# First score maxima folded from ScalarE copies, and residual products fed from a biased input: a decoder kernel on one core

## What was changed

- First maxima (class First, both cross attentions): the tiles are split into copied and direct ones, interleaved in TensorE's order. In layer 0 ScalarE copies all three chunks of 10 tiles to 16-bit rows (30 copies) and VectorE reduces the 9 chunks of the other 3 tiles from PSUM; in layer 1 it is 5 tiles (15 copies) and 2 tiles (6 chunks). VectorE then folds each group of up to four copied tiles in half three times (1444 to 724 to 364 to 184 columns) and reduces the rest. Its program has all direct reads ahead of all folds. In layer 0 the copied rows lie in the second key buffer and a score buffer.
- The input plus bias of norms 2, 4, 5 and 7 is made by VectorE into Z, and the residual is one product for each half. Norms 4 and 7 issue it within the last steps of the attention.
- Layer 0's value bias and the Fourier matrix are made in key tiles 3, 5 and 7 of the last batch. The centring of the output weights moves behind the first batch. The product of the Fourier bias moves behind the variance product of norm 2.
- The queries are split and stored in two parts, those of the first batch first; the row of ones of the second key buffer is loaded later, and the first batch waits for its own alone.
- Layer 1's value product runs ahead of the attention, in other banks, and its copy precedes the first maxima on ScalarE. The first maxima there no longer wait for the low part of the queries.

```diff
+        def dve_biased(x, bias):
+            nc.vector.tensor_scalar(Z, x, bias, None, ALU.add).then_inc(z_made, 1)
+        def pe_residual(k, n, halves=(0, 1)):
+            if n > 0:
+                nc.tensor.wait_ge(z_made, n)
+            for j in halves:
+                nc.tensor.matmul(PS[:, ln_bank(k) + j, 0:HT], wts["centring"], half(X[0] if k == 1 else Z, j), start=True, stop=False, skip_group_check=True)
...
+        class First:
+            def __init__(self, name, spare, groups, tiles, tile_rows, mx, mxc, scored):
+                folded = sum(v.shape[1] for v in groups)
+                self.tiles, self.folded, self.rows, self.MX, self.MXC, self.scored = tiles, folded, tile_rows, mx, mxc, scored
+                kinds = ([(t, c) for t in range(folded) for c in range(3)], [(t, c) for t in range(folded, tiles) for c in range(3)])
+                order = sorted(((k + 0.5) / len(units), kind, k) for kind, units in enumerate(kinds) for k in range(len(units)))
+                self.units = [(kind, k, *kinds[kind][k]) for _, kind, k in order]
+                self.place = {(kind, k): i for i, (_, kind, k) in enumerate(order)}
+                self.direct = kinds[1]
+                self.copied, self.read, self.once, self.twice, self.thrice, self.done = (
+                    sem(f"{name}_{n}") for n in ("copied", "read", "folded_once", "folded_twice", "folded_thrice", "maximum"))
+                self.groups = groups
+                self.WHOLE = groups
+                widths = (724, 364, 184)
+                at, self.PARTS = 0, []
+                for w in widths:
+                    self.PARTS.append(spare[:, at:at + 2 * w].bitcast(BF16).rearrange("p (t s) -> p t s", t=4))
+                    at += 2 * w
+            def bank(self, kind, k):
+                return k % 3 if kind == 0 else 3 + k % 2
+            def pe(self, kind, k, t, c, queries, keys):
+                at, n = KC[c]
+                m = self.rows(t)
+                if kind == 0 and k >= 3:
+                    nc.tensor.wait_ge(self.copied, k - 2)
+                if kind == 1 and k >= 2:
+                    nc.tensor.wait_ge(self.read, k - 1)
+                nc.tensor.matmul(PS[0:m, self.bank(kind, k), 0:n], queries[:, t * 128:t * 128 + m], keys[:, at:at + n], start=True, stop=True).then_inc(self.scored, 1)
+            def act(self):
+                k = 0
+                for rows in self.WHOLE:
+                    for t in range(rows.shape[1]):
+                        for c in range(3):
+                            at, n = KC[c]
+                            nc.scalar.wait_ge(self.scored, self.place[0, k] + 1)
+                            nc.scalar.activation(rows[:, t, at:at + n], PS[:, self.bank(0, k), 0:n], ACT.Copy).then_inc(self.copied, 1)
+                            k += 1
+            def dve_direct(self, k):
+                t, c = self.direct[k]
+                m = self.rows(t)
+                nc.vector.wait_ge(self.scored, self.place[1, k] + 1)
+                nc.vector.tensor_reduce(self.MX[0:m, t, c:c + 1], PS[0:m, self.bank(1, k), 0:KC[c][1]], X_AXIS, ALU.max).then_inc(self.read, 1)
+            def dve_fold(self, g):
+                rows = self.WHOLE[g]
+                n, first = rows.shape[1], sum(v.shape[1] for v in self.WHOLE[:g])
+                once, twice, thrice = (v[:, 0:n, :] for v in self.PARTS)
+                nc.vector.wait_ge(self.copied, 3 * (first + n))
+                if g >= 1:
+                    nc.vector.wait_ge(self.twice, g)
+                nc.vector.tensor_tensor(once, rows[:, :, 0:724], rows[:, :, 720:1444], ALU.max).then_inc(self.once, 1)
+                nc.vector.wait_ge(self.once, g + 1)
+                if g >= 1:
+                    nc.vector.wait_ge(self.thrice, g)
+                nc.vector.tensor_tensor(twice, once[:, :, 0:364], once[:, :, 360:724], ALU.max).then_inc(self.twice, 1)
+                nc.vector.wait_ge(self.twice, g + 1)
+                if g >= 1:
+                    nc.vector.wait_ge(self.done, g + 1)
+                nc.vector.tensor_tensor(thrice, twice[:, :, 0:184], twice[:, :, 180:364], ALU.max).then_inc(self.thrice, 1)
+                nc.vector.wait_ge(self.thrice, g + 1)
+                nc.vector.tensor_reduce(self.MXC[:, first:first + n], thrice, X_AXIS, ALU.max, negate=True).then_inc(self.done, 1)
+            def dve(self, read):
+                for k in range(len(self.direct)):
+                    self.dve_direct(k)
+                nc.vector.wait_ge(self.read, len(self.direct))
+                nc.vector.tensor_reduce(self.MXC[:, self.folded:self.tiles], self.MX[:, self.folded:self.tiles, :], X_AXIS, ALU.max, negate=True).then_inc(self.done, 1)
+                for g in range(len(self.groups)):
+                    self.dve_fold(g)
+                nc.vector.wait_ge(self.done, len(self.groups) + 1)
+                nc.vector.sem_inc(read, 3 * self.tiles)
+        def tile_rows(t):
+            return 128 if t < TILES - 1 else TLAST
...
+        FIRST = First("first0", spare, [KST[1][:, 0:4, :], KST[1][:, 4:8, :], PT[0][:, 0:S].bitcast(BF16).rearrange("p (t s) -> p t s", t=2)], TILES, tile_rows, MX, MXC, mx_mm)
...
-            for unit in range(MAXU):
-                pe_max(unit, 0, 0, True)
+            nc.tensor.wait_ge(kh_ld[0], 16)
+            nc.tensor.wait_ge(qm_ready, 1)
+            for unit in FIRST.units:
+                FIRST.pe(*unit, QM[0], KH[0])
             pe_mt(0)
-            pe_centred(nc.tensor, "l0_wo")
-            for i in range(4):
-                m = nc.tensor.matmul(PS[:, 6, 0:1], wts["l0_wo"][:, i, :], wts["l0_bv"][:, i:i + 1], start=(i == 0), stop=(i == 3))
-            m.then_inc(bo_mm, 1)
-            nc.tensor.wait_ge(ones_ld, 32)
-            nc.tensor.wait_ge(bo_ready, 1)
+            nc.tensor.wait_ge(ones_ld[0], 16)
...
+            def value_bias():
+                pe_centred(nc.tensor, "l0_wo")
+                for i in range(4):
+                    m = nc.tensor.matmul(PS[:, SPARE_BANKS[0], 0:1], wts["l0_wo"][:, i, :], wts["l0_bv"][:, i:i + 1], start=(i == 0), stop=(i == 3))
+                m.then_inc(bo_mm, 1)
...
                     if more and kt == M_AT:
                         pe_mt(b + 1)
+                    if not more and kt == 3:
+                        value_bias()
+                    if not more and kt == 5:
+                        pe_fourier_waves()
+                    if not more and kt == 7:
+                        pe_fourier_matrix()
...
             denominators(B - 1)
-            pe_residual(2, X[1], BO2)
-            pe_fourier_matrix()
+            pe_residual(2, 1)
...
-        def act_half(unit, bank, m, n, scored, read, halves, ready):
-            nc.scalar.wait_ge(scored, unit + 1)
-            if unit >= 4:
-                nc.scalar.wait_ge(read, unit - 1)
-            nc.scalar.activation(halves[unit % 4][0:m, 0:n // 2], PS[0:m, bank, n // 2:n], ACT.Copy).then_inc(ready, 1)
-        def dve_running(unit, bank, m, n, ready, halves, run, read, slot, group, dst, copied):
-            g = unit // group
-            nc.vector.wait_ge(ready, unit + 1)
-            if slot == 0 and g >= 2:
-                nc.vector.wait_ge(copied, g - 1)
-            nc.vector.tensor_tensor_scan(run[g % 2][0:m, slot, 256 - n // 2:256], PS[0:m, bank, 0:n // 2], halves[unit % 4][0:m, 0:n // 2],
-                                         -3.0e38, ALU.max, ALU.max).then_inc(read, 1)
-            if slot == group - 1:
-                nc.vector.wait_ge(read, unit + 3)
-                nc.vector.tensor_reduce(dst, run[g % 2][0:m, :, 255], X_AXIS, ALU.max, negate=True).then_inc(copied, 1)
-        def tile_rows(unit):
-            return 128 if unit // 3 < TILES - 1 else TLAST
...
+                    nc.vector.wait_ge(bo_mm, 1)
+                    nc.vector.tensor_scalar(BO2, PS[:, SPARE_BANKS[0], 0:1], wts["l0_bo"][:, 0:1], None, ALU.add).then_inc(bo_ready, 1)
+                    nc.vector.wait_ge(bo_ready, 1)
+                    dve_biased(X[1], BO2)
+                    dve_fourier_matrix()
...
                         scores((i + 2) // q.R, par, r, i + 2)
+                    else:
+                        nc.tensor.wait_ge(s["subtracted"], q.before("subtracted") + i + 3)
+                        pe_residual(q.norm, q.z_count, (par,))
...
+        FIRST5 = First("first5", spare, [spare[:, at:at + n * S // 2].bitcast(BF16).rearrange("p (t s) -> p t s", t=n) for at, n in ((2560, 3), (4726, 2))], TILES5, rows5, MX5, MXC5, mx5_mm)
...
-                pe_max5(unit, 0, 0, True)
-            pe_product5(1)
-            nc.tensor.wait_ge(g_ev, 2)
+            nc.tensor.wait_ge(cth_ready, 3)
+            nc.tensor.wait_ge(qh_ready, 1)
+            for unit in FIRST5.units:
+                if unit[:2] == (1, 1):
+                    nc.tensor.wait_ge(g_ev, 2)
+                FIRST5.pe(*unit, QH5[0], CTH[0])
+            nc.tensor.wait_ge(ql_ready, 1)
             pe_shift5(0)
...
```

(98 more changed lines are left out.)

23 lines of the change are left out of this document (12 added, 11 removed).

## The computation

```python
def _layernorm(x, axis=-1, eps=1e-05): ...
# layer 0
x = LN(x + mamba(x))                  # norm 1
x = LN(x + cross_attention0(x, ctx))  # norm 2: 16 heads of 8, out = softmax(q k^T / sqrt(8)) v Wo + bo
x = LN(x + fourier_mix(x))            # norm 3: real(ifft(fft(x) * w_freq)) + bias
# layer 1
x = LN(x + grouped_attention(x))      # norm 4: 16 query heads, 4 key heads
x = LN(x + cross_attention1(x, ctx))  # norm 5: 8 heads of 64, out @ Wo + bo
x = LN(x)                             # norm 6, inner norm of the experts' block
x = LN(2 * x + experts_attention(x))  # norm 7: four expert slices, each with its own bias
```

## The kernel as it stood

| | |
|---|---|
| timed, median of 3 | 1025.11 us (1024.33 to 1027.86) |
| profiled execution, its own time | 1022.43 us |
| its span | 1020.6 us |
| mean granted TensorE clock | 0.961 |
| TensorE busy | 932.6 us (91%) |
| VectorE busy | 687.5 us (67%) |
| ScalarE busy | 589.7 us (58%) |
| GpSimd busy | 419.4 us (41%) |
| layer 0, first maxima: first product, first scan, turning of the result | 247.48, 248.52, 272.96 us |
| layer 0, first score product of the first batch | 279.28 us |
| layer 1, first maxima: first product, first scan, product for the shift | 621.72, 622.72, 638.53 us |
| output products of norms 2, 4 and 7 start | 516.13, 608.53, 1011.10 us |

### One profiled run, no edit

The page is one execution under the profiler, slowest core; times in us unless marked ns, Lnnn a source line. Parts: engine busy times, 40 slices in busy tenths (PEclk is TensorE's granted clock), DMA queues, the critical chain, the costliest instruction groups (busy, mean ns, idle before and its releaser), DMA issues.

```text
span 1020.6 us, 16512 instructions
## 1 busy us (share of the span) xinstructions
PE 932.6 (91%) x5590; PEld 558.6 (55%) x5590; DVE 687.5 (67%) x1069; ACT 589.7 (58%) x1165; POOL 419.4 (41%) x273
## 2 busy tenths in 40 slices
PE   6789999996799999999987987999999999999867
PEld 3345555552255555555544554777777777766445
DVE  4699889995878877777115636668768768753162
ACT  3677768773377777777935754453453453443254
POOL 3697667644101110010120120667667667666001
PEclk9999999997599999999997997999999999999999
DMA  2477677857275345342030001110110110100000
GB/s 68 151 235 270 219 274 230 310 177 222 48 216 142 98 126 137 93 117 82 2 96 4 2 1 59 59 30 30 58 29 29 58 29 0 30 1 0 1 1 17
DMA packets 54006, 95.67 MB, mean 94 GB/s; under 512 B 12001, under 2 KB 36481, under 8 KB 53810
## 3 DMA queue, kind: packets, MB, share of 16 engines
q1 hardware_dynamic: 48002, 71.79, 24.3%
q10 hardware_dynamic: 5936, 23.00, 6.3%
HBM read 78.01 MB, written 16.68 MB: 93 GB/s over the span
## 4 chain that ended last, share of the span: by engine, by line
PE 60%; DVE 7%; ACT 5%; issue 3%; POOL 1%; DMA 1%; SPq 0%; ACTq 0%; POOLq 0%; DVEq 0%
PE ps L1515 11%; PE ps L1538 10%; PE ps L924 8%; PE ps L897 8%; PE ps L865 6%; PE ps L1482 4%; DVE arena L1048 3%; PE ps L959 2%; PE ps L1282 2%; ACT arena L1379 2%; POOL arena L1628 1%; PE ps L1495 1%; PE ps L1556 1%; PE ps L1275 1%; DMA arena<-x_wo 1%
## 5 line engine op out<-in xcount | busy, mean ns | idle before, releaser
L1628 POOL TENSOR_TENSOR arena<-arena 128x800 f32<-128x800 f32 x96 | 185.2, 1929 | 111.8 <-ACT arena L1600 111.1
L985 ACT ACTIVATE arena<-ps 128x400 f32<-128x400 f32 (+1 forms) x384 | 167.3, 503 | 61.9 <-PE ps L924 59.3
L1028 DVE TENSOR_REDUCE arena<-ps 128x1 f32<-128x512 f32 (+3 forms) x273 | 162.5, 651 | 39.5 <-PE ps L865 36.2
L1600 ACT ACTIVATE arena<-arena 128x400 f32<-128x400 f32 x192 | 101.0, 536 | 133.3 <-DVE arena L1662 133.1
L1662 DVE TENSOR_TENSOR arena<-ps,arena 128x400 f32<-128x400 f32 x192 | 106.4, 568 | 88.4 <-PE ps L1538 88.4
L1515 PE MATMUL ps<-arena 128*128 128x400 f32 (+1 forms) x384 | 150.6, 501 | 0.4 <-issue 0.4
L604 POOL TENSOR_TENSOR arena<-arena 128x800 f32<-128x800 f32 x63 | 118.4, 1897 | 37.6 <-DVE arena L718 21.5
L865 PE MATMUL ps<-arena 128*128 128x512 bf16 (+3 forms) x312 | 123.0, 404 | 7.4 <-DVE arena L997 3.2
L718 DVE TENSOR_TENSOR_SCAN arena<-ps,arena 128x400 f32<-128x400 f32 x128 | 119.6, 977 | 12.0 <-ACT ps L470 5.5
L924 PE MATMUL ps<-arena 97*128 97x200 bf16 (+1 forms) x768 | 117.9, 252 | 0.0
L332 PE MATMUL ps<-arena,weights_mamba 128*128 128x400 f32 x256 | 96.4, 499 | 0.0
(11 more groups left out here) (223 smaller groups left out, 1338.5 us busy)
## 6 DMA issues: line engine op xcount, KB each, us to landing
arena<-b_rows SPq DMA_DIRECT2D x64, 400.0 KB, 4.3
arena<-k_parts SPq DMA_DIRECT2D x48, 192.0 KB, 4.0
k_parts<-arena ACTq DMA_DIRECT2D x8, 1083.0 KB, 6.8
arena<-k_parts SPq DMA_DIRECT2D x48, 169.0 KB, 3.5
v_rows<-arena ACTq DMA_DIRECT2D x8, 816.0 KB, 10.2
arena<-v_rows SPq DMA_DIRECT2D x8, 816.0 KB, 6.0
ctxT<-ctx_t ACTq DMA_DIRECT2D x8, 722.0 KB, 9.4
ctxT<-ctx_t SPq DMA_DIRECT2D x8, 722.0 KB, 4.3
```

Source lines behind the costliest of these rows:

```text
L985: nc.scalar.activation(PT[kt % 2][0:n, g * HT:(g + 1) * HT], PS[0:n, QK_BANKS[g], 0:HT], ACT.Exp).then_inc(exp_done, 1)
L1028: nc.vector.tensor_reduce(MX[0:m, t, c:c + 1], PS[0:m, max_bank(unit), 0:KC[c][1]], X_AXIS, ALU.max).then_inc(mx_read, 1)
L1628: nc.gpsimd.tensor_tensor(DS[0:n, :], PT5[kt % 2][0:n, :], (ZERO if kt == 0 else DS)[0:n, :], ALU.add).then_inc(ds5, 1)
```

## Measured

Change in run time: -0.93%.

The changed kernel took 1014.59 us (median of 9 runs, 1012.43 to 1017.55) against 1026.05 us (9 runs, 1019.27 to 1029.1). The ratio is 0.9907, 95% interval 0.9881 to 0.9932: 9.5 us faster by the ratio, 7 to 12 by its interval. The profiled execution of the changed kernel took 1015.94 us, with a span of 1014.1, so the two traces lie only 6.5 us apart: the traced execution of the kernel before took 1022.43 us and was one of its faster ones. Its mean granted clock of 0.961 is above that of all fifteen later runs of this kernel, 0.952 to 0.959. A second profiled execution of the changed kernel had a span of 1008.7.

The account below looks back on a forecast made before the run. The prediction took the maxima ahead of each attention's first batch (VectorE sets the pace) and the layer norms (TensorE's residual products run alone) as what matters. Its terms summed to -10.3 us, giving 1015 us, range 1009 to 1021.

Parts of the forecast that it names:

- Value bias: Wait behind layer 0's first maxima: its eight products (1.50 us) and the wait behind them leave the path, -1.9 us.
- norm 2: Between layer 0's denominators and norm 2's output products: these start once the scaled sum is ready, near 513.7 not 516.13, -2.4 us.
- Fourier bias: At norm 2: the Fourier bias moves into a wait, -1.3 us.
- What the last batch takes in: Layer 0's last batch: it takes in the products moved there, costing +0.7 us.
- First maxima of layer 0: Ahead of layer 0's first batch: ScalarE copies 17.2 us, direct reads to near 263.5, folds about 9.5 us; 0.5 us worse.
- Norm 4: Ahead of norm 4's output products: residuals leave the path, scaled sum ready at 606.3 against output at 608.5, -2.1 us.
- Norm 7: Ahead of norm 7's output products: 4.4 us of residuals from 1006.65, scaled sum ready near 1008.2, -2.9 us.
- Bias additions on VectorE: They fit VectorE's 1.2 us gaps, costing +0.3 us.
- First maxima of layer 1: Ahead of layer 1's first batch: value product (3.73 us) and copy no longer end the wait; folds give most back, -1.2 us.
- The way to slower: Folds at one element per cycle, +6.5 us layer 0, +3.5 layer 1; last batch's work +2.5: about 1028 us; slower 0.04.

Follow-up runs that it names:

- a variant with the same norm 4: The changed kernel with GpSimd's block of the third batch's queries held back until layer 0's first maxima are whole: 1008.39 us, one run.

## Looking back

### Why the prediction was right in its total, and where it was not

**Main cause.** The changed kernel is faster because four waits on the path became shorter, each by nearly the same amount in the two traces of the changed kernel:

- from layer 1's query product to its first score product, 21.36 to 18.04 us (-3.3);
- from layer 0's last denominators to the output products of norm 2, 5.62 to 3.21 us (-2.4);
- from the turning of layer 0's maxima to the next product, 2.25 to 0.66 us (-1.6);
- norms 2 and 3 with the load behind them, 21.33 to 20.33 and 20.45 us (-0.9 to -1.0).

Norm 7 adds 1.0 to 2.6 and norm 4 0.7. Two stages took time back: layer 0's first maxima grew by 1.9 to 2.0 us and its last batch by 2.2. That sums to 5.8 us in one trace and 7.5 in the other; the timed gain is 9.5 us, 7 to 12 by its interval. A further 0.6 us lies in norm 1, where VectorE no longer takes the means of the output weights first: from the start of the last store of the value rows to the normed output 8.22 us before and 7.61 after.

The rest isn't in any part of the change that the traces show, and its cause is open. The whole stretch ahead of layer 0's query product is 2.3 and 3.2 us shorter in the two traces. But in the seven traces of the changed kernel and its variants, whose code there is the same, it takes 238.2 to 240.8 us against 241.5 before, so most of that is spread between executions. The same holds from the query product to the first product of the maxima: 6.00 us before, 5.1 to 6.5 in the seven, so the split of the queries shows no clear gain. In the grouped attention up to its last denominators the shortest of the seven took 63.6 us at a granted clock of 0.95 and the longest 67.4 at 0.87, so a part of this spread goes with the clock.

**The total was met in part by luck.** The forecast of 1015 us was met by 1014.59. But it was added up from terms that give 10.3 us, and the same stages in the traces give 6.4 and 8.1 us, norm 1 included. Terms that gave less than forecast (norm 4, the last batch, layer 0's first maxima) were offset by one that gave more (layer 1's first maxima) and by the 1.4 to 3.1 us that no stage explains. Term by term:

**Value bias, norm 2, Fourier bias: right.** The forecast took the value bias's products out of the wait behind layer 0's maxima (-1.9), the residual and Fourier products out of the wait ahead of norm 2's output products (-2.4), and put the Fourier bias into a wait (-1.3). Measured were -1.6, -2.4 and -0.9 to -1.0. In each, TensorE had been the last to be ready, and what it did there could be done elsewhere. These three are read from the stages; no run put them back.

**What the last batch takes in: mis-sized.** The value bias and Fourier products moved into layer 0's last batch were to cost +0.7; measured was +2.2 (20.44 to 22.64 us). The forecast put a third of this work on the path and named no row for that share. The whole of it is there: in that batch the chain runs over TensorE's score and value products one after another, and the bias and Fourier products, 0.81 + 0.91 + 0.47 us, stand in it in full.

**First maxima of layer 0: mis-sized.** Copies by ScalarE and folds behind them in place of the scans were to cost +0.5; measured was +2.0. (Its own terms, the last direct read near 263.5 us and 9.5 us of folds, end at 273.0, level with the 272.96 of before.) ScalarE's 30 copies took 14.67 us, not 17.2, and the direct reads ended at 259.0 us, 14.0 after the first product, where about 16 was expected. But the folds took 13 us and not 9.5. The fold of 2,896 columns took 1.66 us, as estimated by half of the row of 1,600 elements, but 4.30 the first time, because GpSimd's 2.86 us operation on 1,600 columns ran beside it. With that operation held back the first fold took 1.66 us, all the folds 10.6 us, and the stage 24.5 us, where five traces with it in place have 27.1 to 27.5. With the scans put back in layer 0 alone the stage took 25.1 us. So the folds, all behind the last direct read, end 0.6 us sooner than the scans without GpSimd beside them, and 2.0 to 2.4 us later with it. The Trainium skill, VectorE: DVE Perf Modes, The perf-mode tier table, has a two-source operation on 16-bit data in SBUF at twice the rate of one on 32-bit data. The trace agrees, with 1.66 us for 2,896 columns beside 1.83 us for 1,600 with a 32-bit mask. The Trainium skill, GPSIMD Engine Reference, Specifications, says that GpSimd shares its SBUF interfaces with VectorE and contends with VectorE instructions that have two SBUF inputs. The trace agrees, with 4.30 against 1.66 us.

**Norm 4: mis-sized.** The forecast took the residual products off the path for -2.1; measured was -0.7. Their row in the kernel before, 3.9 us, came from an execution whose granted clock was 0.66 there (604.0 to 608.5 us), and the sum took it as their price. With the same products put back, one execution did them at a clock of 1.00, and norm 4 then took 8.50 us from its last denominators to the variance product, where before had shown 10.07. The changed kernel takes 9.35 there with a clock of 0.76 in the output products; a variant with the same norm 4 took 7.66 with a clock of 1.00. At one clock the rearrangement is worth 0.8 us.

**Norm 7: right in size, visible in one trace.** Taking its residual products off the path was forecast at -2.9. The output products started 2.21 us after the last denominators instead of 4.89, -2.7. In the first trace they then ran at a clock of 0.67 and took 1.8 us longer, so 1.0 was left; in the second the clock stayed at 1.00 and the stage went from 8.47 to 5.84, -2.6. With the residual products of norms 4 and 7 put back as they had been, the kernel took 1019.69 us against 1012.91 for the changed kernel on the same chip, ratios 0.9955 and 0.9907 to the kernel before; by the two intervals the rearrangement of both norms is worth 1 to 9 us.

**What the idle wait does to the clock: open.** The changed kernel leaves TensorE idle for 1.6 us ahead of the output products of norms 4 and 7. Over five traces with these waits, the output products behind them ran at a lowered clock 7 times in 10. In the three traces whose waits hold products (the kernel before, the residuals put back, and four products put in whose results nobody reads), it was 0 times in 6, but there the clock was down in the products ahead of them twice. Filling the waits gave a ratio of 0.9879 against 0.9907, with intervals that overlap. The Trainium skill, TensorE: Matmul & The Clock Gate, What's actually happening, says that the throttled state is the default and that activity releases it. The traces agree that the clock comes back under work: a mean of 0.76 over norm 4's 7.14 us of output products, and 1.00 over the 3.7 us behind them. Whether 1.6 us of idling is what lowers it they don't settle, as the same wait was followed by a clock of 1.00 three times.

**Bias additions on VectorE: nothing to see.** They were forecast to cost +0.3; the steps of the grouped attention stay at 3.21 to 3.22 us.

**First maxima of layer 1: mis-sized, and partly for the wrong reason.** Forecast was -1.2, from a value product and its copy that no longer end the wait; measured was -3.3. The first product starts 1.0 us sooner behind the queries (3.05 against 4.07 us), as it no longer waits for their low part, which the sum left out. From there to VectorE's multiplication of the maxima it takes 13.3 instead of 14.6 us. The product of the shift then no longer waits 1.1 us for the copy of the value product. But the move of that product, which the forecast counted as the gain, isn't what bought it: with the product put back behind the maxima the stretch took 17.9 us against 18.0. TensorE there is through the maxima 6.7 us after their first product, where the scans had held it for 12.0, so the value product ends 5.7 us before TensorE is needed again. No run put the scans back in layer 1 alone; the shares of the three are read from the traces.

**The way to slower** that was named, folds at one element per cycle, did not come about; its other half, the work in the last batch paid in full, nearly did (+2.2 of +2.5). Its terms, added to the forecast, give 1026.6 to 1027.3 us and not the 1028 stated.

### What to carry to other kernels

Work moved into a busy batch costs its full length where the chain already runs over that engine, so look at the chain of that batch before calling it free. A product shown on the path is priced at the clock of that execution: multiply its time by the granted clock of its window to have it at full clock before taking it as a saving, and compare stages at the same clock. Here 3.9 us of residual products at a clock near two thirds took 2.7 us at full clock. Before placing a VectorE operation with two inputs in SBUF on the path, look at what GpSimd does beside it: in the traces here that alone decided whether layer 0's folds ended before the scans would have or after.

### What the runs showed of the hardware that was not expected

- A VectorE maximum of two 16-bit tensors, 2,896 columns, took 1.66 us alone and 4.30 us beside a 2.86 us GpSimd operation on 1,600 columns: the 2.64 us more are nearly all of GpSimd's operation, which itself took no longer than alone (2.86 us). It works the other way too: in the changed kernel GpSimd's subtraction of 100 columns took 1.94 us while VectorE's two-input operation of 1.83 us ran, and seven times as many columns took 1.43 us afterwards. In both pairs it was the operation that began later, by 0.09 and 0.11 us, that grew.
- With an idle wait of 1.6 us ahead of them, the output products of norm 4 took 5.45 us up to the variance product in one trace, at a granted clock of 1.00, and 7.13 to 7.14 in four others, at 0.76.
- ScalarE's copies from PSUM to 16-bit rows overlap: 30 of them in 14.67 us, 0.49 each, while the records show means of 0.66 us for 512 columns and 0.59 for 420.
